# A transformer block pair on one core: batch 0's split, features and stores put ahead of batch 1's norm

**Profiler page.** One profiled execution on the slowest core, in us unless ns is written; L12 is line 12 of the kernel. 1 busy time (PEld: TensorE's weight loads), 2 busy tenths in 40 slices (PEclk: granted clock), 3 DMA queues, 4 the chain that ended last, 5 costly groups with the idle time before them and its releaser, 6 DMA issues.

```text
span 611.2 us, 10402 instructions
## 1 busy us (share of the span) xinstructions
PE 501.7 (82%) x3827; PEld 321.1 (53%) x3827; DVE 340.9 (56%) x912; ACT 214.8 (35%) x298; POOL 243.7 (40%) x292
## 2 busy tenths in 40 slices
PE   0787776899999999989888978947887797898893
PEld 0564432444644654464467735943455575653692
DVE  4653586477487757752235651315697888842131
ACT  0446232554456455448644501202231311100120
POOL 5576365133342433336412465552221130332153
PEclk9996798899999999999999989998998999977997
DMA  8306989564156225405699322312857272111220
GB/s 258 154 22 198 314 249 294 153 187 123 34 133 186 63 62 157 121 17 154 156 155 261 112 96 86 105 38 76 237 160 192 68 223 80 54 52 36 87 64 10
DMA packets 73730, 79.86 MB, mean 131 GB/s; under 512 B 11010, under 2 KB 50563, under 8 KB 73424
## 3 DMA queue, kind: packets, MB, share of 16 engines
q1 hardware_dynamic: 70824, 73.15, 42.6%
q0 software_dynamic: 2560, 5.58, 2.6%
q10 hardware_dynamic: 296, 0.47, 0.2%
HBM read 44.07 MB, written 35.72 MB: 131 GB/s over the span
## 4 chain that ended last, share of the span: by engine, by line
PE 55%; DVE 18%; POOL 7%; issue 6%; ACT 6%; DMA 5%; SPq 2%; POOLq 0%; DVEq 0%; ACTq 0%
PE ps_pair L1514 18%; PE ps_accum L1514 16%; PE ps_max_pair L1514 15%; POOL sb_rstd L592 2%; DVE sb_work L1409 2%; DVE sb_stats L1070 2%; DVE sb_mpart L1173 2%; SPq L366 1%; PE ps_turn L1522 1%; POOL xe_scr L612 1%; PE ps_turn L1695 1%; PE ps_max_pair L1522 1%; DMA sb_cols<-in_bias_cols 1%; DMA sb_expert_rows<-xe_scr 1%; DVE sb_y_tmp L1079 1%
## 5 line engine op out<-in xcount | busy, mean ns | idle before, releaser
L1173 DVE TENSOR_REDUCE sb_mpart<-ps_max_pair 128x4 f32<-128x512 f32 x132 | 88.0, 688 | 41.2 <-PE ps_max_pair L1514 40.8
L909 ACT ACTIVATE sb_work<-ps_pair 128x1024 f32<-128x1024 f32 x80 | 81.1, 1025 | 61.5 <-PE ps_pair L1514 60.7
L1514 PE MATMUL ps_max_pair<-sb_ring,sb_m_sets 128*128 128x512 f32 x146 | 64.7, 471 | 8.9 <-DVE sb_mpart L1173 5.4
L669 POOL TENSOR_SCALAR_AFFINE_SELECT sb_work<-sb_work 128x512 f32<-128x512 f32 (+1 forms) x48 | 37.8, 790 | 65.7 <-ACT sb_work L909 65.7
L1514 PE MATMUL ps_pair<-sb_ring,sb_xsets 128*128 128x512 f32 x160 | 57.4, 445 | 3.5 <-ACT sb_work L909 1.4
L1514 PE MATMUL ps_pair<-sb_ident_bf,sb_ones_bf 128*128 128x512 bf16 x185 | 49.1, 421 | 12.3 <-DMA sb_x<-y_scr 8.0
L1514 PE MATMUL ps_accum<-sb_work,sb_v_aug 128*32 128x128 f32 (+3 forms) x768 | 57.9, 400 | 1.1 <-POOL sb_work L669 1.1
L1514 PEld LDWEIGHTS ps_max_pair<-sb_ring,sb_m_sets 128*128 128x128 f32 x146 | 27.0, 192 | 45.5 <-DVE sb_mpart L1173 28.1
L1409 DVE TENSOR_TENSOR sb_work<-ps_pair,sb_cst 128x1024 f32<-128x1024 f32 x32 | 37.5, 1213 | 2.5 <-PE ps_pair L1514 2.5
L1514 PEld LDWEIGHTS ps_pair<-sb_ident_bf,sb_ones_bf 128*128 128x128 bf16 x185 | 19.5, 108 | 35.5 <-issue 10.2
L612 POOL DMA_INDIRECT xe_scr<-sb_exit_rows,sb_slot_all x16 | 15.9, 996 | 54.5 <-DVE sb_slot_all L1154 50.8
(11 more groups left out here) (251 smaller groups left out, 981.2 us busy)
## 6 DMA issues: line engine op xcount, KB each, us to landing
sb_ka_stk<-mk_scr SPq DMA_DIRECT2D x16, 512.0 KB
sb_expert_rows<-xe_scr SPq DMA_DIRECT2D x16, 258.0 KB, 2.8
sb_m_sets<-q_scr SPq DMA_DIRECT2D x16, 256.0 KB
xe_scr<-sb_cst SPq DMA_DIRECT2D x4, 1024.0 KB, 13.0
sb_mw<-in_mw SPq DMA_DIRECT2D x16, 256.0 KB, 5.7
sb_xsets<-k_scr SPq DMA_DIRECT2D x15, 256.0 KB
q_scr<-sb_qs SPq DMA_DIRECT2D x12, 256.0 KB, 3.8
k_scr<-sb_ks SPq DMA_DIRECT2D x12, 256.0 KB, 4.0
```

The source lines that it names most:

```text
L669: pool.affine_select(weights, weights, [[0, weights.shape[1]], [0, HL], [1, P]], ALU.is_ge, 0.0, base=0, channel_multiplier=-1).then_inc(s ...
L909: act.activation(unit_slots(i), pair[u % 2][:], ACT.Exp, scale=SCALE).then_inc(s["exp_done"], 1)
L1173: dve.tensor_reduce(mpart[:, m // NPAIR, m % NPAIR, :], max_banks[m % 2][:].rearrange("p (h k) -> p h k", h=HL), AX.X, ALU.max).then_inc(s ...
L1514: return pe.matmul(dst, lhsT, rhs, start=start, stop=stop, skip_group_check=True)
```

**Timings so far.**

| what | number |
|---|---|
| median of 3 runs | 610.33 us |
| profiled execution, its span | 613.04 us, 611.2 us |
| busy PE, DVE, ACT, POOL | 82%, 56%, 35%, 40% |
| PEclk, the slices from 30.6 us on (15.3 us each) | 9 6 7 9 |
| GpSimd: third clear of the ring, two clears of v_aug | 38.38 to 42.21 us |
| SyncE queue: batch 0's q and k stored, first loads of the ring | from 47.14, from 54.27 us |
| first softmax scores of attention(0) | 107.85 us |

**Computes.**

```python
x = x + 0.5 * L0_ffn(layernorm(x))      # ternary weights, exact gelu, 128 -> 512 -> 128
x = x + L0_attn(layernorm(x))           # 16 heads of 8, causal softmax and a second, linear part
x = x + 0.5 * L0_ffn(layernorm(x))
x = x + 0.5 * L1_ffn(layernorm(x))      # 8 experts, the best one for each token
x = x + L1_attn(layernorm(x))           # linear attention
x = x + 0.5 * L1_ffn(layernorm(x))

# in L0_attn
qk = x @ w_attn.T + b_attn              # q, k; the values are x itself
y_ar = softmax(causal(q k^T * scale)) @ v
qa = -leaky_relu(-q2 * scale, 0.02)     # the "features" of the queries
ka = sigmoid((x[:, :-1] @ w_k2.T + b_k2) * scale * 0.02)
y_ma = tril(qa ka^T) @ (v[1:] - y_ar[:-1])
```

**Modification.** On VectorE, batch 0's split and query features and batch 3's low part (`low(3)`) go ahead of batch 1's normalise. On GpSimd, batch 1's rsqrt and batch 0's low parts go ahead of the last clear of the ring, and the clears of v_aug and `values(0)` go behind the low features of the last batch, ahead of the clear of qa_pad. On the SyncE queue, batch 0's stores of q and k go ahead of the store of batch 1's values, and one wait is added for the ring's clears.

```diff
             keep_values(0)
+            keep_softmax(0)
             keep_values(1)
-            keep_softmax(0)
             hold(sp, s["q_kept"], 48)
             hold(sp, s["k_kept"], 48)
+            hold(sp, s["zeroed"], 6)
...
             def values(b):
 
-                pool.wait_ge(s["pv_mm"], STEPS * b)
+                if b:
+                    pool.wait_ge(s["pv_mm"], STEPS * b)
+                else:
+                    pool.wait_ge(s["zeroed"], 8)
...
             rsqrt(norm_first(3), norm_first(3) % 2)
+            rsqrt(norm_second(1), norm_second(1) % 2)
             add_bias(norm_first(3), 3, 0, s["ffn_base"])
+            low_parts(0)
             clear_ring(3, 4)
+            add_bias(norm_second(1), 1, 1, s["attn_base"])
+            low_features(0)
+            for b in range(2, B):
+                before_attention(b)
+            low_parts(B - 1)
+            low_features(B - 1)
             pool.memset(v_aug[:], 0.0).then_inc(s["zeroed"], 1)
             pool.wait_ge(s["zeroed"], 7)
             pool.memset(v_aug[:, :, :, HD:HD + 1], 1.0).then_inc(s["zeroed"], 1)
-            for b in range(1, B):
-                before_attention(b)
-            low_parts(B - 1)
-            low_features(B - 1)
+            values(0)
             pool.memset(qa_pad[:].bitcast(F32), 0.0).then_inc(s["zeroed"], 1)
-            pool.wait_ge(s["zeroed"], 8)
-            values(0)
...
                 if b >= 2:
                     dve.wait_ge(s["v_kept"], 16 * b - 16)
-                normalise(n, x[b], values_of[b % 2], n % 2)
+                    normalise(n, x[b], values_of[b % 2], n % 2)
                 if last:
                     maxima(0, 6, 8)
-                if b:
-                    split(b - 1, 0)
-                    split(b - 1, 1)
-                    query_features(b - 1)
+                split(b - 1, 0)
+                split(b - 1, 1)
+                query_features(b - 1)
                 if b + 2 < B:
                     low(b + 2)
+                if b == 1:
+                    normalise(n, x[b], values_of[b % 2], n % 2)
```

**Predicted.** The prediction took the front's chain from GpSimd's clears through batch 1's rstd and batch 0's split to batch 3's gelu as the bound: 610.3 - 2.5 = 607.8 us, range 603.5 to 612.

**After the run.** Faster: a run takes 0.68% less time than it did.

The changed kernel takes 607.04 us (median of 20 runs, 603.04 to 611.26), the kernel before beside it 610.38 us (607.28 to 617.09), so the medians differ by 3.3 us. The ratio taken over the runs is 0.9932, with a 95% interval of 0.9908 to 0.9956; of 610.38 us that is 4.1 us less (2.7 to 5.6). Their granted clocks were 0.950 and 0.962 in the mean; over the runs it is 0.960 (31 of the kernel before) and 0.959 (20 of the changed one), so the gain is no difference in the mean clock.

The account below looks back on a forecast made before the run.

Parts of the forecast that it names:

- the case forecast as likeliest, within 2%: Whole kernel: time within 2% of the kernel before, chance 0.93, against 0.04 for faster and 0.03 for slower by over 2%.
- the 2.5 us: Batch 3's first gelu on ScalarE starts at 46.0 instead of 48.51 us, and this gain is carried to the end.
- the move of the other side: Stores of q and k start about 4 us earlier, taken only to cover the added wait and the ring's loads.
- The chain runs from GpSimd's clears over the rstd and the split to the gelu: In the front, clears delay batch 1's rstd, normalise, batch 0's split and batch 3's gelu; reordering gains 2.5 us.
- The stores start 4 us earlier, which covers the added wait and the loads: On the store queue, q and k leave about 4 us earlier, enough for the added wait and the ring's loads.
- The clock may fall elsewhere and give back 2 to 3 us: Strongest way to no gain: batch 1's projection and batch 3's output run some 5 us more at lower clock; about 612 us.
- The clears of v_aug go where GpSimd waits: On GpSimd, these 2 us of clears fit into some 8 us of waiting for the first exponentials, off the path.

**Why the prediction was right in direction and range, and which term was mis-sized.**

**Outcome.** Faster, by 0.68% in the ratio over the runs (medians of 607.04 and 610.38 us), inside the range of 603.5 to 612 us and in the case forecast as likeliest, within 2%. The gain was forecast as 2.5 us and measured as 4.1 (2.7 to 5.6). That the forecast time lies 0.8 us from the median is in part luck: the 2.5 us were worked out on one side of a wait that has two, and the move of the other side was counted as nothing.

**Main cause.** The change brings forward both chains that meet at the first running-maximum scores (TensorE's first product of the q and k that were loaded back from DRAM into the ring, their buffers in SBUF), and the later of the two sets them. TensorE's chain runs through batch 0's split, the features and batch 3's gelu: the gelu moved from 48.51 to 46.39 us. The other runs through the low parts, the stores of q and k, their landing and the loads of the ring: its first load moved from 54.27 to 50.74 us. The scores moved from 60.04 us in one execution of the kernel before and 58.87 in another to 55.16 us. There the two chains now arrive together, TensorE at 55.01 us and the first set of q at 55.11.

With either chain put back, no gain is left. With only the old order of the stores TensorE was as early as in the changed kernel, waited 4.62 us for the ring, and the kernel took 611.77 us, ratio 1.0029 (0.9997 to 1.0062). With only the gelu made late again and the ring loaded early, TensorE idled 3.50 us, its clock fell, and the ratio was 1.0042 (1.0008 to 1.0076). In that profile 2.3 of the 4.9 us by which the scores came later are the delay itself, and 2.5 are slower work at the lower clock. So the share of the gelu in the time is less firmly shown than that of the stores. Each of the two chains was put back a little further than it had stood, the stores by 0.8 us and the gelu by 0.3.

The gain is seen up to the first softmax scores of attention(0), and not behind them. They start 64.6 us after batch 1's moments on VectorE, which stand ahead of all that was changed, and 70.1 and 67.3 us after them in two executions of the kernel before. From these scores to the end the changed kernel took 501.6 us, the kernel before 503.4 and 503.6, and the kernels with parts put back 499.3 to 504.5, so no difference there is clear of that spread.

**"The chain runs from GpSimd's clears over the rstd and the split to the gelu": right, and its size 2.1 instead of 2.5 us.** The feature roundings of ScalarE began at 43.83 us, not at 43.24, because on VectorE the rounding of k took 1.25 us instead of 0.42, and the query features 1.76 instead of 0.68, beside GpSimd's work. The normalise that was put behind ended at 47.33 us, not near 45. The forecast had it read only by TensorE's turn, which came at 49.68 us; GpSimd's second bias sum of batch 1 also stands behind it and waited 0.73 us, on neither chain to the scores.

**"The stores start 4 us earlier, which covers the added wait and the loads": the step that failed.** The 3.8 us were right (47.14 to 43.34 us), and the wait that was added for the ring's clears was covered: these ended at 46.68 us, the landing of k at 50.59. But the 3.8 us were counted as slack, when they are part of the gain. In an execution of the kernel before in which TensorE's clock held, TensorE was through at 57.42 us and waited 1.45 us for the ring, until 58.87. A gain of 2.5 us on TensorE's side alone would have met that wait. The one profile that the forecast was read from had a lower clock there, 0.50 at 53 to 57 us, which made TensorE last and the ring look early. The term put at nothing is the move of the loads. Where the clock held they set the scores before, and counted from batch 1's moments the scores came 3.3 us earlier (20.8 to 17.5 us). Against the profile of the forecast they came 4.8 us earlier (22.3 to 17.5). How often the clock falls there is not known, so how the two mix in the measured gain stays open.

**"The clock may fall elsewhere and give back 2 to 3 us": it fell elsewhere, but not on the work that was named.** From 46 to 60 us, with batch 1's projection and batch 3's output, the granted clock was 1.00 after the change; up to 60 us it was 1.00 in a second execution of the kernel before too, so the fall in the profile that was read does not come in every execution of that program. Behind that, from 64 to 68 us, it was 0.50 in the changed kernel, and 1.00 and 0.99 in the two executions of the kernel before, where the clock fell in this stretch only from about 68 us on. What this costs cannot be seen: from the first maximum scores to the first softmax scores the changed kernel took 47.1 us, the kernel before 47.8 and 46.4. The price was about right: with the gelu late and TensorE idle for 3.50 us the clock went to 0.50, q and k took 3.68 instead of 1.98 us, and the slower work came to 2.5 us in all. TensorE: Matmul & The Clock Gate of the Trainium skill, in "HAM oscillation", says that a wait of TensorE that is long enough sends its clock to the lower level and that the work behind it starts slow; that run agrees. With shorter pauses the trace went both ways: 1.57 and 1.40 us came ahead of a fall in one execution of the kernel before, 0.83 and 1.40 us ahead of none in another.

**"The clears of v_aug go where GpSimd waits": right.** They now run from 89.31 to 91.38 us, qa_pad's clear ends at 98.93, and GpSimd's next work comes at 104.66 us, after 5.73 us of waiting.

**Each part is needed.** With VectorE's old order the gelu stayed early but the first store of q left 1.8 us later: ratio 0.9994 (0.9962 to 1.0026). With GpSimd's old order, 2.1 us later: 0.9990 (0.9960 to 1.0019). The low parts need all of it: the split early on VectorE, GpSimd free, and the queue not holding the store of batch 1's values ahead. These two intervals leave room for up to about 2.4 us of gain, so how much each part keeps is open.

Why a late store costs so much is seen in the changed kernel's chain: from the start of the issue of k's last store to its landing 4.06 us pass, then come four loads of the ring, issued one after the other from 50.74 to 52.28 us, and 2.79 us until the first set of q is in. DMA: Bandwidth & Descriptors of the Trainium skill, in "Two DMAs through the same engine are not ordered", says that a load of what a store wrote has to wait for the store's completion; here that wait, with its 4.06 us, stands on the path, and an earlier store moves all of it.

**What to carry to other kernels.**

Where a wait has two inputs, work out both arrival times before and after the change: an early transfer is slack only if the compute that meets it is later, and a gain on one side ends where the other begins. Take both arrivals from more than one execution; one profile with a lower clock in a stretch can make the wrong side look last. A store that another queue entry reads back is worth an early place in its queue, ahead of stores whose data come later and that nobody waits for.

**What the runs showed of the hardware.**

Where VectorE and GpSimd worked beside each other on SBUF, the one or the other took longer. The timelines of VectorE and of GpSimd, first of the kernel before, where GpSimd was idle during the normalise (until 45.06 us), then of the kernel after, where it took low parts and cleared the ring (41.79 to 46.68 us):

```profile
43.53 1.11 DVE L1079 TENSOR_SCALAR sb_values<-sb_x,sb_mv,sb_rstd 128x128 f32<-128x128 f32 x4 [4.40 <-POOL sb_rstd L592]
...
45.23 0.68 DVE L1166 SCALAR_TENSOR_TENSOR sb_qaf<-sb_qf 128x512 f32<-128x512 f32 x1
...
45.06 1.99 POOL L601 TENSOR_TENSOR sb_qs<-sb_qf,sb_qs 128x512 fp32r<-128x512 f32 x1 [1.56 <-DVE sb_qs L1162]
```

```profile
42.04 1.76 DVE L1173 SCALAR_TENSOR_TENSOR sb_qaf<-sb_qf 128x512 f32<-128x512 f32 x1
43.72 0.68 DVE L1096 TENSOR_TENSOR sb_xs<-ps_turn,sb_xs 128x512 fp32r<-128x512 f32 x1
44.32 3.01 DVE L1086 TENSOR_SCALAR sb_values<-sb_x,sb_mv,sb_rstd 128x128 f32<-128x128 f32 x4
...
41.79 1.46 POOL L602 TENSOR_TENSOR sb_qs<-sb_qf,sb_qs 128x512 fp32r<-128x512 f32 x1
```

The normalise went from 1.11 us, with GpSimd idle, to 3.01 us beside the low part of k and the clear. The query features ran beside GpSimd's low part of q in both kernels: before, the features took 0.68 us and the low part 1.99; after, the features took 1.76 us and the low part 1.46. The subtraction that reads PSUM kept its 0.68 us. SBUF — State Buffer of the Trainium skill, in "Who interferes with whom", says that the two engines share a pair of ports, which one of them holds for a whole instruction while the other stands; these rows agree, though no run here took the one engine's work away to show it alone.

In the changed kernel with a wait placed ahead of ScalarE's first activation of the gelu table, the wait did not hold back the table load: the load began at 46.84 us and took 1.28 us, and only the activation behind it waited, 0.44 us, for GpSimd's clear.
